# Some score maxima taken as q k2 + relu(q k1 - q k2) in an attention and expert kernel

**Trace summary.** The page is one execution under the profiler, slowest core; times in us unless marked ns, Lnnn a source line. Parts: engine busy times, 40 slices in busy tenths (PEclk is TensorE's granted clock), DMA queues, the critical chain, the costliest instruction groups (busy, mean ns, idle before and its releaser), DMA issues.

```text
span 647.0 us, 9587 instructions
## 1 busy us (share of the span) xinstructions
PE 551.7 (85%) x3117; PEld 282.1 (44%) x3117; DVE 451.2 (70%) x753; ACT 361.7 (56%) x527; POOL 107.4 (17%) x119
## 2 busy tenths in 40 slices
PE   6887456699999999998989999989989979989860
PEld 5766322233333334333434433334334557867640
DVE  3888579588888887886878887897841524653652
ACT  4655300477777776677757778767777614323210
POOL 2000000100000131300032130014030500131744
PEclk9999855699999999898989999999999979999995
DMA  6899799207634643835549486242001535677876
GB/s 195 283 333 380 148 307 172 46 12 123 109 68 89 132 80 102 179 57 128 79 144 229 111 227 100 42 68 66 2 9 30 208 114 155 186 230 231 261 240 188
DMA packets 79201, 94.82 MB, mean 147 GB/s; under 512 B 18468, under 2 KB 62644, under 8 KB 79028
## 3 DMA queue, kind: packets, MB, share of 16 engines
q1 hardware_dynamic: 69172, 79.43, 49.1%
q0 software_dynamic: 3072, 8.39, 4.1%
q10 hardware_dynamic: 6912, 6.42, 3.0%
HBM read 53.71 MB, written 38.03 MB: 142 GB/s over the span
## 4 chain that ended last, share of the span: by engine, by line
PE 47%; ACT 12%; DVE 10%; DMA 6%; issue 6%; POOL 3%; SPq 1%; ACTq 0%; DVEq 0%; POOLq 0%
PE psum L1345 13%; PE psum L1335 12%; ACT probs L958 9%; DVE max_part L1007 8%; PE psum L1422 6%; PE psum L1306 4%; DMA ys<-probs 3%; PE psum L1364 2%; DMA q_stack<-max_rows 2%; PE psum L1324 1%; PE psum L1408 1%; DMA q_stack<-ys,back_at 1%; ACT o_raw L908 1%; POOL q_stack L788 1%; POOL x_norm L767 1%
## 5 line engine op out<-in xcount | busy, mean ns | idle before, releaser
L1007 DVE TENSOR_REDUCE max_part<-psum 128x2 f32<-128x1024 f32 x256 | 295.5, 1217 | 69.9 <-PE psum L1306 68.5
L958 ACT ACTIVATE probs<-psum 128x1024 f32<-128x1024 f32 (+1 forms) x320 | 259.5, 852 | 110.9 <-PE psum L1335 103.9
L1335 PE MATMUL psum<-q_stack,k_stack 50*128 50x512 f32 x512 | 150.6, 482 | 16.6 <-DMA q_stack<-max_rows 7.7
L1306 PE MATMUL psum<-k_stack,q_stack 48*128 48x512 f32 x512 | 125.4, 465 | 17.8 <-DVE max_part L1007 13.1
L1345 PE MATMUL psum<-probs,v_stack 128*17 128x512 f32 x1024 | 138.5, 614 | 0.0
L1335 PEld LDWEIGHTS psum<-q_stack,k_stack 50*128 50x128 f32 x512 | 61.5, 189 | 154.4 <-ACT probs L958 101.7
L1422 PE MATMUL psum<-we_t,probs 128*128 x280 | 77.6, 401 | 14.1 <-DVE probs L1206 9.1
L1306 PEld LDWEIGHTS psum<-k_stack,q_stack 48*128 48x128 f32 x512 | 64.6, 202 | 57.2 <-DVE max_part L1007 53.3
L944 ACT ACTIVATE probs<-psum 128x256 f32<-128x256 f32 x70 | 26.6, 383 | 73.3 <-PE psum L1408 69.0
L775 POOL DMA_INDIRECT xs<-x_norm,row_at x32 | 32.0, 999 | 178.5 <-DVE row_at L1135 170.0
L1206 DVE TENSOR_TENSOR probs<-psum,k_stack 128x256 f32<-128x256 f32 x70 | 29.4, 423 | 45.7 <-PE psum L1422 37.7
(11 more groups left out here) (128 smaller groups left out, 393.2 us busy)
## 6 DMA issues: line engine op xcount, KB each, us to landing
k_stack<-k_parts SPq DMA_DIRECT2D x96, 128.0 KB, 4.8
q_stack<-xs SPq DMA_DIRECT2D x70, 128.0 KB, 2.7
ys<-probs SPq DMA_DIRECT2D x70, 128.0 KB, 2.7
k_parts<-stage SPq DMA_DIRECT2D x16, 512.0 KB, 7.6
q_stack<-q_parts SPq DMA_DIRECT2D x96, 64.0 KB, 4.0
we_t<-in_L_ffn_We_dram SPq DMA_DIRECT2D x20, 256.0 KB, 6.1
xs<-zeros SPq DMA_DIRECT2D x2, 2560.0 KB, 11.9
v_parts<-v_stage SPq DMA_DIRECT2D x8, 544.0 KB, 9.1
```

The lines of the kernel that those rows point to most:

```text
L958: nc.scalar.activation(probs[:, uu % 2, at:at + n, :], psum[:, bank:bank + n, :], ACT.Exp, scale=SCALE).then_inc(exp_done, 1)
L1007: nc.vector.tensor_reduce(max_part[:, group % 2, 2 * h:2 * h + 2, t, half:half + 1], psum[:, bank:bank + 2, :], AX_X, ALU.max).then_inc(sc ...
L1306: last = nc.tensor.matmul(psum[:, MAXB + 2 * (i % 2) + u, :], q_stack[rows, g, h, t * P:(t + 1) * P], k_stack[rows, g, h, half * 512:(half ...
L1335: last = nc.tensor.matmul(psum[:, KEYED + m - at if n == 2 else SINGLE, :], k_stack[rows, g, h, st * P:(st + 1) * P], q_stack[rows, g, h, ...
```

**Starting point.**

| | before |
|---|---|
| runs | 662.72, 649.0, 663.51 us (median 662.72) |
| profiled execution | 648.74 us, span 647.0 us |
| TensorE busy | 551.7 us (85%) |
| VectorE busy | 451.2 us (70%), of which 256 reductions of score items 295.5 us, 1217 ns each |
| ScalarE busy | 361.7 us (56%), of which 320 exponentials 259.5 us |
| GpSimd busy | 107.4 us (17%) |
| chain that ended last | TensorE 47%, ScalarE 12%, VectorE 10%, DMA 6% |

**Reference program.**

```python
qp = (layernorm(x) @ Wq.T + bq).reshape(4, 512, 16, 16)       # batch, query, head, feature
kp = (ctx @ Wq.T + bq).reshape(4, 1024, 16, 16)
vp = (ctx @ Wq.T + bq).reshape(4, 1024, 16, 16)
scores = einsum('blhe,bshe->bhls', qp, kp)                    # 512 x 1024 for each batch and head
attn = softmax(0.25 * scores, axis=-1)
x = x + einsum('bhls,bshd->blhd', attn, vp).reshape(4, 512, 256) @ Wo.T + bo
# then x = x + experts(layernorm(x)): 20 experts, the best 2 for each token
```

**Patch.** Two of the eight pairs of items of each group (seven of eight in group 0) are "lifted". For a lifted pair the first item accumulates q k1 and, with negated queries, -q k2 in the same two banks; ScalarE writes the relu of the difference to SBUF; the second item is q k2, and VectorE adds the two and takes the maximum in one instruction for each head. GpSimd negates the queries (ScalarE for group 0, into the query stack's place of the last group, whose load is moved behind the first rows of maxima). GpSimd's order of work is changed to hold the negations, and some semaphores are merged.

```diff
+    LIFTED = (1, 5)
+        def lifted(group, i):
+            return i // 2 > 0 if group == 0 else i // 2 in LIFTED
...
+            def negate(group):
...
+                for u in range(2):
+                    rows = slice(u * ROWS, u * ROWS + MROW)
+                    nc.gpsimd.tensor_scalar(
+                        neg_q[rows, g], q_stack[rows, g, 1, :].rearrange("p (t l) -> p t l", t=LT)[:, 0::2, :].bitcast(F32),
+                        -1.0, None, ALU.mult).then_inc(negated, 1)
...
-            for g in range(1, NG):
+            for g in range(1, NG - 1):
                 load_stack(sp, 0, g)
             wait_stored(sp, B)
             place_max(1, 0)
+            load_stack(sp, 0, NG - 1)
...
+            def raise_first(n):
+                act.wait_ge(scores_done, n + 1)
...
+                nc.scalar.activation(lift_in(n), psum[:, MAXB:MAXB + 2, :], ACT.Relu).then_inc(lift_ready, 1)
...
                             if (uu, f) == (0, 1) and b + g > 0:
                                 copy_out(NG * b + g)
+                            item = FIRST + 4 * unit + 2
+                            if f == 2 and item < ITEMS * NG * B and lifted(item // ITEMS, item % ITEMS):
+                                raise_first(item)
...
+                if lifted(n // ITEMS, i):
+                    if half:
+                        dve.wait_ge(scores_done, n + 1)
+                        dve.wait_ge(lift_ready, lifts(n))
+                        over = lift_in(n - 1)
+                        for u in range(2):
+                            nc.vector.tensor_tensor_reduce(
+                                out=over[:, u, :], in0=psum[:, bank + u, :], in1=over[:, u, :], scale=1.0, scalar=LEAST,
+                                op0=ALU.add, op1=ALU.max,
+                                accum_out=max_part[:, group % 2, 2 * h + u, t, 0:1]).then_inc(scores_read, 1)
+                    return
...
+                lift_first = half == 0 and lifted(group, i)
                 for u in range(2):
                     rows = slice(u * ROWS, u * ROWS + MROW)
                     last = nc.tensor.matmul(psum[:, MAXB + 2 * (i % 2) + u, :], q_stack[rows, g, h, t * P:(t + 1) * P],
-                                            k_stack[rows, g, h, half * 512:(half + 1) * 512], start=True, stop=True)
+                                            k_stack[rows, g, h, half * 512:(half + 1) * 512], start=True,
+                                            stop=not lift_first)
+                if lift_first:
...
+                    for u in range(2):
+                        rows = slice(u * ROWS, u * ROWS + MROW)
+                        minus = neg_q[rows, g, t // 2] if group else q_stack[rows, NG - 1, h, t * P:(t + 1) * P]
+                        last = nc.tensor.matmul(psum[:, MAXB + u, :], minus, k_stack[rows, g, h, 512:1024],
+                                                start=False, stop=True)
```

More of the change, by code:

```diff
@@ L479, in attend_and_feed @@
     FIRST = ITEMS * 3 // 2
+    LIFTED = (1, 5)
+    LEAST = -3.0e38
     PHASES = ((0, 1, 2), (3,))
@@ L525, in attend_and_feed @@
         max_part = sb("max_part", [P, 2, GH, LT, 2], F32)
+        neg_q = sb("neg_q", [P, NG, len(LIFTED), P], F32R)
+        lift = sb("lift", [P, 2, 512], F32)
         neg_max = sb("neg_max", [P, GH, LT], F32)
@@ L601, in attend_and_feed @@
         scores_read = sem("scores_read")
+        first_negated = sem("first_negated")
+        negated = sem("negated")
+        lift_ready = sem("lift_ready")
+        max_cleared = sem("max_cleared")
         max_ready = sem("max_ready")
@@ L659, in attend_and_feed @@
         count_ready = sem("count_ready")
-        over_ready = sem("over_ready")
-        tiles_ready = sem("tiles_ready")
         to_ready = sem("to_ready")
@@ L669, in attend_and_feed @@
         past_ready = sem("past_ready")
-        past_sum_ready = sem("past_sum_ready")
-        from_ready = sem("from_ready")
         row_tab_ready = sem("row_tab_ready")
@@ L674, in attend_and_feed @@
         back_sum_ready = sem("back_sum_ready")
-        back_f_ready = sem("back_f_ready")
         back_ready = sem("back_ready")
@@ L689, in scored, with lifts, lift_in @@
             return i // 4 % LT, i // 2 % HP, i % 2
+        def lifted(group, i):
+            return i // 2 > 0 if group == 0 else i // 2 in LIFTED
+        def lifts(n):
+            group, i = divmod(n, ITEMS)
+            before_it = (ITEMS // 2 - 1) + len(LIFTED) * (group - 1) if group else 0
+            return before_it + sum(lifted(group, 2 * p) for p in range((i + 1) // 2))
+        def lift_in(n):
+            if n < FIRST:
+                at = 2 * (lifts(n) % 2)
+                return probs[:, 1, at:at + 2, :]
+            return lift[:]
         def where(c, usual, last):
@@ L713, in looked_up @@
             return eng.snap(taken[i % GRIP], min_val=0, max_val=most[ph])
+        lifted_at = [n for n in range(0, ITEMS * NG * B, 2) if lifted(n // ITEMS, n % ITEMS)]
         SMALL = 6
@@ L722, in _ @@
         def _(pool):
+            def negate(group):
+                b, g = group // NG, group % NG
+                pool.wait_ge(stack_loaded[g], 16 * LOADS * (b + 1))
+                wait(pool, scores_done, ITEMS * (group - NG + 1))
+                for u in range(2):
[3 more added lines that the diff above has]
+                        -1.0, None, ALU.mult).then_inc(negated, 1)
+                pool.wait_ge(negated, 2 * group)
+            for group in range(1, NG):
+                negate(group)
             pool.wait_ge(small_loaded, 16 * SMALL)
@@ L745, in _ @@
             nc.gpsimd.tensor_copy(held[:], region[:]).then_inc(held_ready, 1)
[L747 to L750, removed]
+            pool.wait_ge(held_ready, 1)
             def residual(c, h):
@@ L792, in fetch, with front @@
                             n += 1
-            for c in range(B - 1):
-                if c:
+            def front(c):
+                group = NG * (c + 1)
+                negate(group + 3)
+                if c > 0:
                     scatter(c - 1)
+                    pool.wait_ge(scattered[c - 1], 16 * PAIRS_IN)
+                if group + 4 < NG * B:
+                    negate(group + 4)
                 residual(c, 0)
                 residual(c, 1)
+                if group + 5 < NG * B:
+                    pool.wait_ge(total_ready, 2 * (c + 1))
+                    negate(group + 5)
                 invert(c)
                 norm(c)
+                if group + 6 < NG * B:
+                    pool.wait_ge(norm_ready, LT * (c + 1))
+                    negate(group + 6)
+            for group in range(NG, NG + 3):
+                negate(group)
+            pool.wait_ge(x_loaded, 16 * B)
+            for c in range(B):
+                nc.gpsimd.tensor_tensor(total[:, LT * c:LT * (c + 1), :], total[:, LT * c:LT * (c + 1), :],
+                                        bo_row[:].unsqueeze(1).to_broadcast([P, LT, D]), ALU.add).then_inc(bo_added, 1)
+            pool.wait_ge(bo_added, B)
+            for c in range(B - 1):
+                front(c)
             scatter(B - 2)
@@ L944, in copy_rows @@
                 nc.scalar.activation(rows_t[:, n % ROWS_T, :], psum[:, TURNED[n % 2], 0:D], ACT.Copy).then_inc(rows_copied, 1)
-            copy_max(1)
+            def raise_first(n):
+                act.wait_ge(scores_done, n + 1)
+                held = lifts(n) - (2 if n < FIRST else 1)
+                if held >= 0:
+                    act.wait_ge(scores_read, lifted_at[held] + 2)
+                nc.scalar.activation(lift_in(n), psum[:, MAXB:MAXB + 2, :], ACT.Relu).then_inc(lift_ready, 1)
+            act.wait_ge(stack_loaded[0], 16 * LOADS)
+            for u in range(2):
+                rows = slice(u * ROWS, u * ROWS + MROW)
+                nc.scalar.activation(q_stack[rows, NG - 1], q_stack[rows, 0].bitcast(F32), ACT.Copy,
+                                     scale=-1.0).then_inc(first_negated, 1)
+            for n in range(FIRST):
+                if n == ITEMS + 2:
+                    copy_max(1)
+                if n % 2 == 0 and lifted(n // ITEMS, n % ITEMS):
+                    raise_first(n)
             for b in range(B):
@@ L1002, in reduce @@
             def reduce(n, group, i):
-                dve.wait_ge(scores_done, n + 1)
                 t, h, half = scored(i)
                 bank = MAXB + 2 * (i % 2)
+                if lifted(n // ITEMS, i):
[9 more added lines that the diff above has]
+                    return
+                dve.wait_ge(scores_done, n + 1)
                 nc.vector.tensor_reduce(max_part[:, group % 2, 2 * h:2 * h + 2, t, half:half + 1],
@@ L1144, in count_tiles @@
                 nc.vector.tensor_tensor(count[:], held[:, ph], region[:, ph], ALU.subtract).then_inc(count_ready, 1)
-                dve.wait_ge(count_ready, ph + 1)
+                dve.wait_ge(count_ready, 3 * ph + 1)
```

(39 more changed lines are left out.)

**Effect.** The kernel now needs 8.5% more time.

The change made the kernel slower: 708.77 us median (701.68 to 716.97) against 655.86 us for the kernel before (a fourth run of it took 645.49 us), a ratio of 1.0849 (95% interval 1.0763 to 1.0936). The profiled execution took 709.94 us, its span is 708.2 us against 647.0 us: 61.2 us more.

A forecast was written before the change was run, and what follows sets the result against it. The prediction took a chain passing between TensorE and ScalarE to bound the attention loop. Its terms, +30 - 5 - 6 + 1 = +20 us, taken as +17, gave 673 us, range 654 to 692.

The forecast's parts named there:

- The relu lengthens ScalarE's chain: Attention loop: a relu between third and fourth exponential delays the next unit by 1.03 us, 29 times, +30 us.
- The 3 us taken off because some relus would find ScalarE idle: Whole sum: +20 us was taken as +17, as some relus would find ScalarE idle.
- The two matmuls more cost nothing: Attention loop: the two extra matmuls lie beside the third exponential and cost nothing.
- Relief of VectorE brings 5 us: Attention loop: sums replacing reductions free some 32 us of VectorE, of which only about 5 us ends a wait.
- The earlier row maxima bring 6 us: Ahead of the loop: the last of three stack loads now follows the row maxima, -6 us.
- a first group that takes 0.9 us longer: First group: a pair of reductions traded for four matmuls and a relu in series, about +1 us.
- The step that failed: Whole kernel: the terms were summed as +30 - 5 - 6 + 1 = +20 us, taken as +17.
- The way to a faster kernel that was named: Loop: relus fit ScalarE's idle time, VectorE's backlog is the limit; 0.3 us a unit gained, about 640 us; over 2% faster: 0.16.

**Why the prediction was wrong.**

The main cause of the slowdown is the relu that the change puts between the third and the fourth exponential of 29 units, by its own length (0.91 us a unit, 26 us) and by what it does to TensorE's clock. With GpSimd's second layer norm put ahead of a negation of queries that delays it, cutting the relu to 64 of 512 columns took the kernel from 686.7 to 647.6 us, 39 us. The other cause is that delay itself: the reordering alone took the changed kernel from 708.8 to 686.7 us, 22 us. The direction was forecast, and that the relu lengthens ScalarE's chain too; the size was not: 17 us more were forecast (673 us, at most 692), and by the medians it was 53 us more (708.8 against 655.9 us).

- **The relu lengthens ScalarE's chain: right, a little too dear.** Said was 29 x 1.03 = 30 us. At full clock a lifted unit is 0.91 us longer, as ScalarE's instructions overlap by about 0.1 us: 26 us. With the relu cut to 64 of 512 columns a unit is only 0.17 us longer, though the added matmuls and sums stay. The 3 us taken off because some relus would find ScalarE idle did not come: each of the 9 lifted units at full clock is 0.89 to 0.93 us longer.
- **The two matmuls more cost nothing: right** at full clock: with the relu cut short, the matmuls, the sums and what is left of the relu together make a unit only 0.17 us longer.
- **Relief of VectorE brings 5 us: too much.** TensorE's waits on score items for VectorE went from 4.8 to 4.1 us over the loop.
- **The earlier row maxima bring 6 us: right.** From the row maxima's leaving to the first keyed matmul it took 6.9 us instead of 13.8, and the loop starts 7.2 us earlier, with a first group that takes 0.9 us longer, about as forecast.
- **The step that failed: the sum had no term for the clock.** It added 0.9 to 1 us of waiting for ScalarE to each lifted unit and took every row of TensorE at the clock of before. But in that wait TensorE idles, and its granted clock dropped from 1.0 to 0.5, the 1.2 GHz level, for 106 us of the loop against 20 us before, 18.7 us of it in the two units of the late norms told below. By what is left of the profiled loop's 71 us after relu and GpSimd, the half clock costs some 28 us, an estimate and a high one. It was tested with the norm put ahead of the negation: four more pairs of matmuls under each relu, which change no value, brought the half clock in the loop from 77 to 24 us and the time from 686.7 to 671.0 us, 16 us. The 23 units from the third on, where no late norm plays a part, are the plainest: with 0.9 us of idle time in each of 12 lifted ones they had 30.7 us at half clock in the changed kernel and 20.5 us with the norm first, and none with the matmuls added, where TensorE idles for at most 0.38 us; none either with the relu cut short, without a relu, or in the kernel before. The Trainium skill, page "TensorE: Matmul & The Clock Gate", section "A second HAM failure mode: psum-queue depth-cycling", tells of a kernel in which short, frequent idling between groups of matmuls makes the clock swing between its two levels; the traces here agree, by the same 23 units.
- **A term that was left out: GpSimd's order.** The diff sets a negation of queries ahead of the second layer norm in GpSimd's order of work. The negation waits for a stack that is still being loaded, so the norm behind it, ready to start at 283.5 us, started at 291.6 us, and TensorE waited 8.7 us for its rows. This came in two of the three batches, 17 us in all. With the norm put ahead of that negation the wait fell from 17.3 to 1.2 us and the kernel took 686.7 us; with the order kept and no relu in the loop at all, the kernel still took 674.0 us, with two units 9 and 10 us too long. These waits, too, bring half clock: 19.4 us in those two units without any relu.
- **The way to a faster kernel that was named** took VectorE's backlog for the real limit. It was not: with 34 us less work on it, TensorE's waits for it in the loop fell by 0.7 us.

With the norm put first and the relu cut short, the kernel took 647.6 us, 0.989 of the kernel before (0.981 to 0.997), so the relu, its clock and GpSimd's order are all of the loss. How the 39 us of the relu divide is less sure: 29 x 0.74 = 21 us are the length that was cut, read from the units, and the other 17 or 18 us fit the 16 us that the added matmuls gave back. Why an idle time of 0.9 us lowers the clock in some lifted units and not in others stays open.

**What to carry to other kernels.**

Work moved off a busy engine helps only if that engine ends waits: here 34 us of VectorE's time were worth at most 1 us, while 0.9 us on the chain between two engines, 29 times, cost 26 us, and some 16 us more because the waiting engine's clock fell. Where a change lets TensorE idle a little more often, price the rows at the lower clock too. And read where a new instruction stands in its engine's order of work: one that waits for a load must not stand ahead of one that others wait for.

**What the runs showed of the hardware.**

- The clock was not the same for the same instructions. The lifted units 4, 6, 8 and 10 of the first batch ran at full clock with the norm put ahead of the negation, and with 2.7 to 3.4 us at half clock each in the changed kernel, though the two kernels have the same instructions up to there. Runs of one kernel follow the clock: the changed kernel took 701.7 us at a mean granted clock of 0.901, 707.6 at 0.891 and 709.9 at 0.887.
- GpSimd's negation of 48x256 numbers takes 0.85 us, nearly as long as ScalarE's relu of 128x1024 (1.02 us).
